# Two linear layers with adapters: the three direct adapter products with stationary weight tiles

## The chip, the core and the metric

The kernel runs on one core of a Trainium2 chip. The metric is the device time of one execution in microseconds. The engines are called TensorE (PE in the profile, its weight loads PEld), VectorE (DVE), ScalarE (ACT), GpSimd (POOL) and SyncE (SP), which issues most of the DMAs.

## The reference, cut to what matters

x is [8, 128, 512] in fp32: 8 batches of 128 tokens. Each batch has its own adapter matrix, chosen by an index.

```python
w = L0_cond_weight[itok_B_0_15]                       # one 512x512 matrix for each batch
y = einsum('bsi,boi->bso', x, w)                      # the adapter products
x = x + einsum('bsi,oi->bso', y, w_deq) + bias0       # w_deq: weight times block scales; product F
c = x @ W1.T + bias1 + 0.5 * (x @ lora_A[label]) @ lora_B.T      # product C
base = c @ W_org.T                                    # product G
q = c.mean(tokens) @ Wq.T; coeffs = softmax(q @ keys.T / sqrt(128))
delta = (coeffs * (c @ down)) @ up                    # products D and U, 8 experts
out = x + base + delta
```

## The kernel before, in words

All of it is one hand-written program: every engine has its own list of instructions, and semaphores connect them. The weights come in chunks of 512 KB (two of the four 128-row tiles of a 512x512 matrix) through eight staging buffers; SyncE issues them in the fixed order of the list `stream`. The batches are worked in two halves of four.

fp32 accuracy is reached in two ways. Most products split each operand into a high and a low part in the type fp32r, and make three passes (high by high, high by low, low by high; L691 to L693). ScalarE writes the high part by a rounding copy, and VectorE the low part by a subtraction. The other way is a plain fp32 product on unsplit operands. The adapter products of the first three batches (`DIRECT = 3`) take that way, because their operands need no splitting once they have landed.

The stages that matter here:

- **Warm-up** (L886): 11 fp32 products of a tile of zeros, 128 columns each, into bank 7, before the first load lands.
- **A(b)**, the adapter product of batch b, in two chunks. For a direct batch (L719), x's tile is stationary (128 input features by 128 tokens), and the weight moves, 512 output features wide: 4 products over the 4 input tiles. y lands in `y_bank[b % 2]` as tokens by features.
- **turn_y(b)** (L737): the next product needs y as features by tokens. ScalarE copies y to `y_tok` (`copy_y`, L342), TensorE transposes its four 128x128 blocks into `t_bank` (bank 2), ScalarE writes the high part into `y_pair` (`split_y`, L349) and VectorE the low part (a subtraction recorded at the helper's line, L482). All batches take this way.
- **F, half 0, first pair** (`stage_f0_first`): 48 passes of 256 columns over the y of batches 0 and 1, of which the first 24 use tiles 0 and 1 of the weight wd and the last 24 tiles 2 and 3. wd's tiles are first multiplied by their block scales on VectorE (`scale_wd`, L497), then split like the others. The third turn stands between the two sets of 24.
- Then A(3) and A(4), F's second pair of half 0 (batches 2 and 3), and the rest: A(5) to A(7), F of half 1, the label products (L807, 256 columns a pass), C, D, G and U, and the output. The query (L862) is a plain fp32 product with full 128x128 weights and 8 moving columns.

GpSimd waits until the third `copy_y` is done before it begins to load the label adapters. F's product waits on `y_lo` (VectorE's splits of y, counted), and on `wd_lo` (those of wd).

Of the kernel before, what the change touches and what calls it, by code (L numbers as in the profile page):

```python
# [37 lines left out]
ACT = mybir.ActivationFunctionType  # L38
AXIS_X = mybir.AxisListType.X

P = 128

def adaln_ffn_program(nc, xT, adapter_ids, labels, w0, wd, wd_scale, bias0, w1, bias1,
# [22 lines left out]
    WARM_UP = 11  # L67
# [40 lines left out]
    with ExitStack() as ctx:  # L108
# [21 lines left out]
        zeros = sb("zeros", [P, P])  # L130
# [95 lines left out]

        def half_x1(h, m):
            return x1[:, HB * h:HB * (h + 1), m, :]
# [50 lines left out]
        def _(pool):  # L279
# [8 lines left out]
            pool.wait_ge(y_copied, DIRECT)  # L288
# [14 lines left out]
        def _(act):  # L303
# [34 lines left out]
            def copy_y(b):  # L338
                act.wait_ge(a_done, CHUNKS * (b + 1))
                if b >= 2:  # L340
                    act.wait_ge(y_turned, b - 1)
                nc.scalar.activation(y_tok[b % 2][:, :], y_bank[b % 2][:, :], ACT.Copy).then_inc(y_copied, 1)  # L342

            def split_y(b):
                act.wait_ge(y_turned, b + 1)
                if b >= HB:
# [3 lines left out]
                                     t_bank[:, :].rearrange("p (k s) -> p k s", k=KT), ACT.Copy)\  # L350
# [63 lines left out]
            copy_y(0)  # L414
            split_y(0)
            copy_y(1)
            split_wd(0)
            split_wd(1)
            split_y(1)
            copy_y(2)  # L420
# [59 lines left out]
        def _(dve):  # L480
# [36 lines left out]
            def split_y(b):  # L517
                dve.wait_ge(y_hi, b + 1)
                at = (b % HB) * S
                low(y_pair[1][:, :, at:at + S], t_bank[:, :].rearrange("p (k s) -> p k s", k=KT),  # L520
# [94 lines left out]
            split_y(0)  # L615
            scale_wd(0)
# [3 lines left out]
            split_y(1)  # L620
# [66 lines left out]
        def _(pe):  # L687
# [16 lines left out]
            def stage_a(b, c, meanwhile=None):  # L704
# [3 lines left out]
                if c == 0 and b >= 2:  # L708
                    pe.wait_ge(y_copied, b - 1)
# [6 lines left out]
                for kk in range(CK):  # L716
                    k = c * CK + kk
                    if direct:
                        last = nc.tensor.matmul(y_bank[b % 2][:, :], x1[:, b, k, :],  # L719
                                                staged[n % STAGES][:, kk * FEAT:(kk + 1) * FEAT],  # L720
                                                start=k == 0, stop=k == KT - 1)
# [7 lines left out]
            def turn_y(b):  # L729

                pe.wait_ge(y_copied, b + 1)
                if b:
                    pe.wait_ge(y_lo, b)
                else:
                    pe.wait_ge(ident_ready, 1)
# [31 lines left out]
            def stage_f0_first(meanwhile):  # L767

                pe.wait_ge(y_lo, HB // 2)
                for c in range(CHUNKS):  # L770
# [3 lines left out]
                    if c == 0:  # L774
                        meanwhile()
# [109 lines left out]
            for _ in range(WARM_UP):  # L885
                nc.tensor.matmul(bank[7][:, 0:P], zeros[:, :], zeros[:, :], start=True, stop=True)  # L886
            stage_a(0, 0)
            stage_a(0, 1)
            for b in range(1, DIRECT):
                stage_a_and_turn(b)  # L890
            stage_f0_first(lambda: turn_y(DIRECT - 1))
# [68 lines left out]
```

## Time and profile before

| what | value |
|---|---|
| median of 3 runs | 159.67 us (159.4 to 159.76) |
| the profiled execution | 159.25 us, of which the span is 157.6 us |
| TensorE busy | 151.4 us, 96% of the span |
| weight loads busy | 125.9 us, 80% |
| VectorE, ScalarE, GpSimd busy | 77.0, 58.3 and 8.5 us |
| direct products (L719) | 24 passes in the trace, 11.1 us busy |
| transposes (L737) | 32 passes in the trace |

A pass begins before the one ahead of it is through, so the durations of passes overlap; what a pass costs is the distance from start to start, or a stretch of the chain divided by its passes. The span begins with the first instruction, and the time of a run holds 1.65 us more than the span.

### The profile page before, as it was taken

How to read it: one execution, taken by the hardware profiler on the slowest of the kernel's cores; microseconds unless marked ns; L12 is line 12 of the kernel's file. 1: busy time of each engine (PE TensorE's matmuls, PEld its weight loads, DVE VectorE, ACT ScalarE, POOL GpSimd, SP SyncE). 2: the span in 40 equal slices, each digit the busy share in tenths (PEclk: the TensorE clock that was granted, in tenths of full speed). 3: DMA queues.
4: the chain of work that ended last, by engine and by line, in shares of the span. 5: the costliest groups of instructions: out<-in, count | busy, mean ns of one | idle time of the engine just before them, and what ended most of it. 6: DMA issues, size and time to landing. Idle time of an engine off the chain costs nothing.

```text
span 157.6 us, 2104 instructions
## 1 busy us (share of the span) xinstructions
PE 151.4 (96%) x780; PEld 125.9 (80%) x780; DVE 77.0 (49%) x137; ACT 58.3 (37%) x111; POOL 8.5 (5%) x24
## 2 busy tenths in 40 slices
PE   6689999999999999999999999999999999999992
PEld 6535499889898888998889788778888888889892
DVE  0001799589997975756850364427344413000221
ACT  3002598496879526422901612036443200000000
POOL 2000002162240000000000000000000000000000
PEclk9999999999999999999999999999999999999999
DMA  2899999999977000000000000000000042200224
GB/s 70 271 330 421 408 403 405 397 399 308 402 221 244 0 0 0 4 0 0 0 0 0 4 0 0 0 0 0 4 0 0 0 125 75 67 4 0 67 67 133
DMA packets 10074, 19.03 MB, mean 121 GB/s; under 512 B 1360, under 2 KB 5456, under 8 KB 10064
## 3 DMA queue, kind: packets, MB, share of 16 engines
q1 hardware_dynamic: 8992, 17.57, 31.1%
q0 software_dynamic: 496, 1.05, 2.2%
q10 hardware_dynamic: 576, 0.27, 0.6%
q8 instruction: 6, 0.10, 0.3%
q14 instruction: 4, 0.03, 0.1%
HBM read 16.79 MB, written 2.10 MB: 120 GB/s over the span
## 4 chain that ended last, share of the span: by engine, by line
PE 91%; DMA 4%; SPq 2%; issue 1%; DVE 0%
PE bank L691 27%; PE bank L692 26%; PE bank L693 26%; PE bank L719 5%; DMA staged<-w 4%; PE bank L807 2%; PE bank L737 2%; PE bank L823 1%; SPq L254 1%; SPq L249 1%; PE bank L862 1%; PE bank L875 0%; DVE x L611 0%; SPq L262 0%; SPq L244 0%
## 5 line engine op out<-in xcount | busy, mean ns | idle before, releaser
L611 DVE TENSOR_TENSOR x<-bank,x 128x512 f32<-128x512 f32 (+1 forms) x9 | 5.7, 632 | 25.4 <-PE bank L693 25.4
L691 PE MATMUL bank<-y_hi,wd_hi 128*128 128x256 f32 (+1 forms) x60 | 17.8, 297 | 0.0
L692 PE MATMUL bank<-y_lo,wd_hi 128*128 128x256 f32 (+1 forms) x60 | 17.4, 290 | 0.0
L693 PE MATMUL bank<-y_hi,wd_lo 128*128 128x256 f32 (+1 forms) x60 | 17.4, 289 | 0.0
L719 PE MATMUL bank<-staged,x 128*128 128x512 f32 x24 | 11.1, 598 | 2.1 <-DMA staged<-w 2.1
L482 DVE TENSOR_TENSOR y_lo<-bank,y_hi 128x512 fp32r<-128x512 f32 x8 | 5.5, 684 | 14.5 <-ACT y_hi L349 14.5
L692 PE MATMUL bank<-x1s_lo,w_hi 128*128 128x512 f32 x32 | 12.5, 390 | 0.0
L691 PE MATMUL bank<-x1s_hi,w_hi 128*128 128x512 f32 x32 | 12.5, 390 | 0.0
L691 PEld LDWEIGHTS bank<-y_hi,wd_hi 128*128 128x128 f32 x60 | 11.4, 190 | 1.3 <-DVE y_lo L482 1.1
L693 PE MATMUL bank<-x1s_hi,w_lo 128*128 128x512 f32 x32 | 12.5, 389 | 0.0
L693 PEld LDWEIGHTS bank<-y_hi,wd_lo 128*128 128x128 f32 x60 | 11.4, 191 | 0.2
L692 PEld LDWEIGHTS bank<-y_lo,wd_hi 128*128 128x128 f32 x60 | 11.4, 191 | 0.2
L482 DVE TENSOR_TENSOR worg_lo<-staged,worg_hi 128x1024 fp32r<-128x1024 f32 x8 | 9.7, 1223 | 2.2 <-ACT worg_hi L330 1.3
L719 PEld LDWEIGHTS bank<-staged,x 128*128 128x128 f32 x24 | 4.2, 190 | 7.0 <-issue 7.0
L342 ACT ACTIVATE y_tok<-bank 128x512 f32<-128x512 f32 x8 | 4.8, 597 | 13.2 <-PE bank L719 9.6
L357 ACT ACTIVATE x1s_hi<-x 128x512 fp32r<-128x512 f32 x8 | 5.0, 630 | 9.8 <-DVE x L528 8.4
L602 DVE SCALAR_TENSOR_TENSOR c_lo<-bank,coeffs,c_hi 128x128 fp32r<-128x128 f32 x16 | 4.5, 344 | 6.4 <-ACT c_hi L410 6.4
L482 DVE TENSOR_TENSOR down_lo<-staged,down_hi 128x1024 fp32r<-128x1024 f32 x6 | 7.1, 1218 | 0.3 <-ACT down_hi L330 0.3
L693 PEld LDWEIGHTS bank<-x1s_hi,w_lo 128*128 128x128 f32 x32 | 6.0, 188 | 1.3
L692 PEld LDWEIGHTS bank<-x1s_lo,w_hi 128*128 128x128 f32 x32 | 6.0, 188 | 1.2
L692 PE MATMUL bank<-c_lo,wd_hi 128*128 128x512 f32 (+1 forms) x20 | 6.9, 347 | 0.0
L691 PE MATMUL bank<-c_hi,wd_hi 128*128 128x512 f32 (+1 forms) x20 | 6.9, 347 | 0.0
(116 smaller groups left out, 351.0 us busy)
## 6 DMA issues: line engine op xcount, KB each, us to landing
staged<-w SPq DMA_DIRECT2D x18, 512.0 KB, 9.1
x<-xT SPq DMA_DIRECT2D x7, 256.0 KB, 7.8
out<-x SPq DMA_DIRECT2D x7, 256.0 KB, 2.6
staged<-wd SPq DMA_DIRECT2D x2, 512.0 KB, 9.6
staged<-worg SPq DMA_DIRECT2D x2, 512.0 KB, 8.1
staged<-down SPq DMA_DIRECT2D x2, 512.0 KB, 7.8
staged<-up SPq DMA_DIRECT2D x2, 512.0 KB, 4.2
lora_a_sb<-lora_a POOLq DMA_DIRECT2D x8, 64.0 KB, 5.2
```

Source lines behind the costliest of these rows:

```text
L249: sp.dma_start(staged[n % STAGES][:, :], src[:, c * CCOLS:(c + 1) * CCOLS])\
L342: nc.scalar.activation(y_tok[b % 2][:, :], y_bank[b % 2][:, :], ACT.Copy).then_inc(y_copied, 1)
L357: nc.scalar.activation(by_batch(x1_pair[0][:, m, :]), half_x1(h, m), ACT.Copy).then_inc(f_hi, 1)
L482: return nc.vector.tensor_tensor(out_lo, value, f32(hi), ALU.subtract)
L602: last = nc.vector.scalar_tensor_tensor(h_of[h][1][:, t, cols], bank[group_bank[g]][:, cols], coeffs[:, t, HB * h + b:HB * h + b + 1], f32 ...
L611: nc.vector.tensor_tensor(x1_tile, by_batch(bank[at][:, :])[:, b0:b1, :], x1_tile, ALU.add)\
L691: nc.tensor.matmul(acc, s_hi, m_hi, start=first, stop=False)
L692: nc.tensor.matmul(acc, s_hi, m_lo, start=False, stop=False)
L693: return nc.tensor.matmul(acc, s_lo, m_hi, start=False, stop=last)
L719: last = nc.tensor.matmul(y_bank[b % 2][:, :], x1[:, b, k, :], staged[n % STAGES][:, kk * FEAT:(kk + 1) * FEAT], start=k == 0, stop=k == K ...
L737: last = nc.tensor.transpose(t_bank[:, k * P:(k + 1) * P], y_tok[b % 2][:, k * P:(k + 1) * P], ident[:, :])
L807: last = nc.tensor.matmul(misc_bank[:, cols], a_tile, part[:, k, cols], start=k == 0 and part is x1_pair[0], stop=k == KT - 1 and part is ...
```

## The change

The three direct products exchange their operands. A 128x128 tile of the weight is stationary now, and x's tile moves, 128 tokens wide. Each product of 512 columns becomes four of 128 columns, one for each block of output features, and y lands in `bank[b]` (banks 0, 1 and 2 for the three batches) as features by tokens. `split_y` reads it there, so the copies, the transposes and the waits for them stay only for batches 3 to 7. Since four accumulations share a bank, none of them opens it by itself: the warm-up does, with three products of zeros, 512 columns wide, one into each of the banks, and the zeros' tile is four times as wide.

The splits of y for batches 0 and 1 are put next to each other on ScalarE and VectorE, ahead of wd's. GpSimd's loads wait for the third direct product itself in place of its copy.

```diff
-    WARM_UP = 11
-        zeros = sb("zeros", [P, P])
+        zeros = sb("zeros", [P, TOK])
+        def turned_in(b):
+            return bank[b] if b < DIRECT else t_bank
...
-            pool.wait_ge(y_copied, DIRECT)
+            pool.wait_ge(a_done, CHUNKS * DIRECT)
...
             def split_y(b):
-                act.wait_ge(y_turned, b + 1)
+                if b < DIRECT:
+                    act.wait_ge(a_done, CHUNKS * (b + 1))
+                else:
+                    act.wait_ge(y_turned, b - DIRECT + 1)
...
-                                     t_bank[:, :].rearrange("p (k s) -> p k s", k=KT), ACT.Copy)\
+                                     turned_in(b)[:, :].rearrange("p (k s) -> p k s", k=KT), ACT.Copy)\
...
-            copy_y(0)
             split_y(0)
-            copy_y(1)
+            split_y(1)
             split_wd(0)
             split_wd(1)
-            split_y(1)
-            copy_y(2)
...
             split_y(0)
+            split_y(1)
             scale_wd(0)
             scale_wd(1)
             split_wd(0)
             split_wd(1)
-            split_y(1)
...
-                if c == 0 and b >= 2:
-                    pe.wait_ge(y_copied, b - 1)
+                if c == 0 and DIRECT <= b < DIRECT + 2:
+                    pe.wait_ge(y_lo, b - 1)
+                elif c == 0 and b >= DIRECT + 2:
+                    pe.wait_ge(y_copied, b - 1 - DIRECT)
...
-                        last = nc.tensor.matmul(y_bank[b % 2][:, :], x1[:, b, k, :],
-                                                staged[n % STAGES][:, kk * FEAT:(kk + 1) * FEAT],
-                                                start=k == 0, stop=k == KT - 1)
+                        for m in range(KT):
+                            at = kk * FEAT + m * P
+                            last = nc.tensor.matmul(bank[b][:, m * P:(m + 1) * P], staged[n % STAGES][:, at:at + P],
+                                                    x1[:, b, k, :], start=False, stop=k == KT - 1 and m == KT - 1)
...
-            for _ in range(WARM_UP):
-                nc.tensor.matmul(bank[7][:, 0:P], zeros[:, :], zeros[:, :], start=True, stop=True)
+            for b in range(DIRECT):
+                nc.tensor.matmul(bank[b][:, :], zeros[:, 0:P], zeros[:, :], start=True, stop=False)
             stage_a(0, 0)
             stage_a(0, 1)
             for b in range(1, DIRECT):
-                stage_a_and_turn(b)
-            stage_f0_first(lambda: turn_y(DIRECT - 1))
+                stage_a(b, 0)
+                stage_a(b, 1)
+            stage_f0_first()
```

Three places show the order. First TensorE from the start of its list to F's first passes, before (L886 is the warm-up, L719 the direct products, L737 the transposes, L691 to L693 F):

```order
L886 MATMUL bank<-zeros 128x128 x11
L719 MATMUL bank<-staged,x 128x512 x6
L737 MATMUL bank<-ident,y_tok 128x128 x4
L719 MATMUL bank<-staged,x 128x512 x4
L737 MATMUL bank<-ident,y_tok 128x128 x4
L719 MATMUL bank<-staged,x 128x512 x2
L691 MATMUL bank<-y_hi,wd_hi 128x256
L692 MATMUL bank<-y_lo,wd_hi 128x256
L693 MATMUL bank<-y_hi,wd_lo 128x256
```

And the same stretch now, with lines moved down by the new code (L889 the warm-up, L726 the direct products, L694 to L696 F):

```order
L889 MATMUL bank<-zeros 128x512 x3
L726 MATMUL bank<-x,staged 128x128 x48
L694 MATMUL bank<-y_hi,wd_hi 128x256
L695 MATMUL bank<-y_lo,wd_hi 128x256
L696 MATMUL bank<-y_hi,wd_lo 128x256
```

The twelve products of 512 columns became one block of 48 of 128 columns. The four transposes each of batches 0 and 1 are gone from between them, and those of batch 2 from the middle of F's first pair, further down.

On VectorE, the start of the list before (L482 is any subtraction that makes a low part, L497 the scaling of wd):

```order
L614 MEMSET zeros 128x128
L482 TENSOR_TENSOR y_lo<-bank,y_hi 128x4x128
L497 TENSOR_TENSOR staged<-staged,scale_sb 128x512 x2
L482 TENSOR_TENSOR wd_lo<-staged,wd_hi 128x512 x2
L482 TENSOR_TENSOR y_lo<-bank,y_hi 128x4x128
L497 TENSOR_TENSOR staged<-staged,scale_sb 128x512 x2
L482 TENSOR_TENSOR wd_lo<-staged,wd_hi 128x512 x2
L482 TENSOR_TENSOR x_lo<-x,x_hi 128x512
L482 TENSOR_TENSOR worg_lo<-staged,worg_hi 128x1024 x2
```

And now (L485 the subtraction, L500 the scaling):

```order
L617 MEMSET zeros 128x512
L485 TENSOR_TENSOR y_lo<-bank,y_hi 128x4x128 x2
L500 TENSOR_TENSOR staged<-staged,scale_sb 128x512 x2
L485 TENSOR_TENSOR wd_lo<-staged,wd_hi 128x512 x2
L500 TENSOR_TENSOR staged<-staged,scale_sb 128x512 x2
L485 TENSOR_TENSOR wd_lo<-staged,wd_hi 128x512 x2
L485 TENSOR_TENSOR x_lo<-x,x_hi 128x512
L485 TENSOR_TENSOR worg_lo<-staged,worg_hi 128x1024 x2
```

The second split of y moved from behind the first two scalings and splits of wd to a place ahead of them; what follows stands as it did.

On ScalarE, the same place before (L342 copies y, L349 rounds it, L335 rounds wd):

```order
L342 ACTIVATE y_tok<-bank 128x512
L349 ACTIVATE y_hi<-bank 128x4x128
L342 ACTIVATE y_tok<-bank 128x512
L335 ACTIVATE wd_hi<-staged 128x512 x2
L349 ACTIVATE y_hi<-bank 128x4x128
L342 ACTIVATE y_tok<-bank 128x512
L335 ACTIVATE wd_hi<-staged 128x512 x2
```

And now (L355 rounds y, L338 wd):

```order
L355 ACT_TABLE_LOAD
L355 ACTIVATE y_hi<-bank 128x4x128 x2
L338 ACTIVATE wd_hi<-staged 128x512 x4
L316 ACTIVATE x_hi<-x 128x512
L326 ACTIVATE worg_hi<-staged 128x1024 x2
```

The copies are gone, the second rounding of y moved ahead of wd's, and wd's four roundings stand together.

## Rows read from the trace of the kernel before

**Rows 1.** The page: busy time by engine, and the last chain by engine.

```profile
PE 151.4 (96%) x780; PEld 125.9 (80%) x780; DVE 77.0 (49%) x137; ACT 58.3 (37%) x111; POOL 8.5 (5%) x24
...
PE 91%; DMA 4%; SPq 2%; issue 1%; DVE 0%
```

**Rows 2.** Timeline of TensorE: start us, us, line, tiles, count [idle before, releaser].

```profile
7.74 3.67 PE L719 MATMUL bank<-staged,x 128*128 128x512 f32 x8 [1.47 <-DMA staged<-w]
12.03 1.95 PE L719 MATMUL bank<-staged,x 128*128 128x512 f32 x4 [0.63 <-DMA staged<-w]
...
18.14 1.88 PE L719 MATMUL bank<-staged,x 128*128 128x512 f32 x4
19.87 0.39 PE L691 MATMUL bank<-y_hi,wd_hi 128*128 128x256 f32 x1
```

**Rows 3.** Waits: engine, line, waited for: us, times, longest.

```profile
PE bank L719 <- DMA staged<-w: 2.1, 2, 1.5
```

**Rows 4.** Timeline of VectorE, 0 to 23 us.

```profile
0.98 0.17 DVE L614 MEMSET zeros<- 128x128 f32 x1 [0.98 <-PEq L952]
15.09 0.69 DVE L482 TENSOR_TENSOR y_lo<-bank,y_hi 128x512 fp32r<-128x512 f32 x1 [13.94 <-ACT y_hi L349]
16.53 1.29 DVE L497 TENSOR_TENSOR staged<-staged,scale_sb 128x512 f32<-128x512 f32 x2 [0.74 <-DMA staged<-wd]
17.92 1.29 DVE L482 TENSOR_TENSOR wd_lo<-staged,wd_hi 128x512 fp32r<-128x512 f32 x2
19.13 0.68 DVE L482 TENSOR_TENSOR y_lo<-bank,y_hi 128x512 fp32r<-128x512 f32 x1
19.73 1.28 DVE L497 TENSOR_TENSOR staged<-staged,scale_sb 128x512 f32<-128x512 f32 x2
21.20 1.29 DVE L482 TENSOR_TENSOR wd_lo<-staged,wd_hi 128x512 fp32r<-128x512 f32 x2 [0.19 <-ACT wd_hi L335]
```

**Rows 5.** Timeline of ScalarE, 0 to 30 us.

```profile
11.45 0.60 ACT L342 ACTIVATE y_tok<-bank 128x512 f32<-128x512 f32 x1 [7.42 <-PE bank L719]
14.46 0.60 ACT L349 ACTIVATE y_hi<-bank 128x512 fp32r<-128x512 f32 x1 [2.42 <-PE bank L737]
...
29.08 0.60 ACT L342 ACTIVATE y_tok<-bank 128x512 f32<-128x512 f32 x1 [2.08 <-PE bank L693]
```

**Rows 6.** Chain that ended last, pieces in time: start us, us, what.

```profile
18.30 1.72 PE bank L719 x4
...
23.00 0.44 PE bank L737 x4
...
44.62 1.91 PE bank L807 x16
```

**Rows 7.** Groups by form, 0 to 20 us: count, busy us, mean ns.

```profile
L719 PEld LDWEIGHTS bank<-staged,x 128*128 128x128 f32 x24 | 4.2, 190 | 7.0 <-issue 7.0
...
L737 PE MATMUL bank<-ident,y_tok 128*128 128x128 f32 x8 | 1.2, 272 | 0.0
```

**Rows 8.** Timeline of weight loads, the query.

```profile
100.41 0.99 PEld L862 LDWEIGHTS bank<-c_mean,wq_sb 128*128 128x128 f32 x8
```

**Rows 9.** Line L886 alone, one stretch: us, busy (instructions), granted clock, DMA.

```profile
1.20:6.50 5.30, 5.06 (x22) 4.77 (x22) 1.00 0.55 152
```

**Rows 10.** Line L249, the issue at 8.2 us.

```profile
L249 SPq DMA_DIRECT2D staged<-w x1: 333/333/333, 8.2 to 8.2; - x1
...
DMA to landing us min/median/max: 9.4/9.4/9.4
```

**Rows 11.** Timeline of TensorE, 26 to 33 us.

```profile
26.14 0.40 PE L691 MATMUL bank<-worg_hi,x_hi 128*128 128x512 f32 x1
...
31.84 0.39 PE L693 MATMUL bank<-down_hi,x_lo 128*128 128x512 f32 x1
32.26 0.39 PE L691 MATMUL bank<-y_hi,wd_hi 128*128 128x256 f32 x1
```

More of the change, by code:

```diff
@@ L339, in copy_y @@
                 act.wait_ge(a_done, CHUNKS * (b + 1))
-                if b >= 2:
-                    act.wait_ge(y_turned, b - 1)
+                if b >= DIRECT + 2:
+                    act.wait_ge(y_turned, b - DIRECT - 1)
                 nc.scalar.activation(y_tok[b % 2][:, :], y_bank[b % 2][:, :], ACT.Copy).then_inc(y_copied, 1)
             def split_y(b):
-                act.wait_ge(y_turned, b + 1)
+                if b < DIRECT:
+                    act.wait_ge(a_done, CHUNKS * (b + 1))
+                else:
+                    act.wait_ge(y_turned, b - DIRECT + 1)
                 if b >= HB:
@@ L519, in split_y @@
                 at = (b % HB) * S
-                low(y_pair[1][:, :, at:at + S], t_bank[:, :].rearrange("p (k s) -> p k s", k=KT),
+                low(y_pair[1][:, :, at:at + S], turned_in(b)[:, :].rearrange("p (k s) -> p k s", k=KT),
                     y_pair[0][:, :, at:at + S]).then_inc(y_lo, 1)
@@ L729, in turn_y @@
             def turn_y(b):
[L731 to L734, printed above, removed]
+                pe.wait_ge(y_copied, b - DIRECT + 1)
+                pe.wait_ge(y_lo, b)
+                if b == DIRECT:
                     pe.wait_ge(ident_ready, 1)
@@ L765, in f_tile, with stage_f0_first @@
                 return last
-            def stage_f0_first(meanwhile):
+            def stage_f0_first():
                 pe.wait_ge(y_lo, HB // 2)
@@ L773, in stage_f0_first @@
                         f_tile(0, 0, m, range(c * CK, (c + 1) * CK))
-                    if c == 0:
-                        meanwhile()
             def stage_f0_second(meanwhile):
```

## The prediction

> **What bounds the kernel now.** I read the page first: TensorE is busy for 96% of the span, and the chain that ended last lies on it for 91% [rows 1]. The DMA part of that chain, 4% of 157.6 us, is one piece near the start: TensorE has idle time ended by a landing ahead of 7.74 us and of 12.03 us [rows 2], and nowhere else [rows 3]. So the run has a part fed by loads up to 12.03 us, and a part behind it in which a microsecond saved on TensorE is saved, unless something else is late. Next I read VectorE and ScalarE up to 30 us [rows 4, 5], because they decide when the block product F of half 0 can begin. It begins at 19.87 us [rows 2], just behind VectorE's second split of y, which ends at 19.13 + 0.68 = 19.81 us [rows 4]. TensorE itself came free at about the same moment: its last four direct passes, 0.43 us each (4 in 1.72) [rows 6], start from 18.14 us [rows 2] and are through at 19.86. Two limits meet there, and the change must be read against them: what ends last at F's start, TensorE, VectorE or a load.
>
> **The cost of one pass.** An fp32 product is two passes in the trace, each with its weight load: 12 products of 512 columns are 24 passes of 0.43 us. The change issues 48 products of 128 columns, so 96 passes. If columns alone counted, 96 × 0.43/4 = 10.3 us is what 24 × 0.43 was. The question is the weight load: there are 96 in place of 24, and one takes 190 ns [rows 7], longer than the pass that must cover it. The stretch of the direct products has no row of this shape, so I bound the pass:
> - below: a transpose is a 128-column pass of fp32 with its own load, and four go in 0.44 us, 0.110 each [rows 6]; I take 0.109;
> - nearest: the query's fp32 products load full 128x128 fp32 weights too and move 8 columns. Their 8 loads take 0.99 us from first start to last end [rows 8], so (0.99 − 0.19)/7 = 0.114 from load to load. Loads alone hardly hold the pass back;
> - above: L807, 256 columns a pass with a full load each, goes at 1.91/16 = 0.119 [rows 6].
> I take 0.112, between the two rows of fp32 form, and keep 0.109 and 0.119 for the range.
>
> The warm-up shows the new form itself, 128-column fp32 passes with a load each: 4.77 us of loads lie inside 5.06 us of passes [rows 9], so there they run beside each other. The Trainium skill, page "TensorE: Matmul & The Clock Gate", section "Part 3: Packing small matmuls — row/col tiling", says that a weight load overlaps running matmuls only when its row group is a different one, and these loads fill all rows; the trace disagrees, by the two numbers just given. Rival 3 has the time that such loads would give.
>
> **The change, part by part.** First the warm-up. Its zeros grow fourfold, so a memset of 0.17 us [rows 4] becomes at most 0.68, and TensorE starts by 1.7 us. Three products of 512 columns are 1536 columns against 11 × 128 = 1408, so 5.06 us [rows 9] becomes 5.5, over by 7.3 us. The first load ends TensorE's wait at 7.74 [rows 2], so this costs nothing; were it to run past 7.74, product 0's slack would still take 0.6 us of it.
>
> Product 0: 32 passes × 0.112 = 3.6 us from 7.74, through at 11.4 us, while the next load ends TensorE's wait at 12.03 (at the upper bound 3.8 us, 11.6). The transposes of products 0 and 1, 0.44 us each [rows 6], stood behind 12.03 us and go, but not all of that comes back.
>
> Product 1: from 12.03 us, 0.07 for the first pass (the first four took 1.95 = 0.60 + 3 × 0.45 [rows 2], longer by that than three gaps of 0.43), and 31 × 0.112: the last pass starts at 15.57. Then 0.27 us until it is out (a 128-column pass [rows 7]); 0.04 until ScalarE starts (7.74 + 3.67 = 11.41 to 11.45 [rows 2, 5]); 0.63 from ScalarE's y_hi to VectorE's y_lo (14.46 to 15.09 [rows 4, 5]). So y_lo starts at 16.51. The change moves this split ahead of wd's scaling on VectorE. Behind it there now stand two scalings and two splits of wd, for which F's first half waits. They start 0.60 after y_lo (19.13 to 19.73 [rows 4]), at 17.11 in place of 16.53, and take the same 2.68 us to the end of wd's low part (16.53 to 17.92 + 1.29 [rows 4]): 19.79, and 0.06 more to TensorE (19.81 to 19.87): F may start at 19.85 us. On ScalarE the splits no longer stand behind copies of y (0.60 us each [rows 5]), so it is not later.
>
> Product 2, meanwhile: its second chunk is issued at 8.2 us and lands 9.4 later, at 17.6 [rows 10]; with 0.1 to start, 0.07 and 16 × 0.112 it is through at 19.6. So TensorE is 0.26 us earlier than 19.86, and VectorE takes it: F's start moves from 19.87 to 19.85, a gain of 0.02 us. VectorE ends last there, and the load is the next limit.
>
> F's first half is 48 passes with the third transpose in their middle, 0.44 us [rows 6], which goes. The second 24 need VectorE's next four operations. These ended at 21.20 + 1.29 = 22.49 [rows 4]; their chain starts 0.60 behind the last wd split, at 19.7 as before (19.73), and TensorE asks at 19.85 + 24 × 0.119 = 22.7: hidden, with 0.2 us to spare. So the 0.44 us comes off in full.
>
> Further on, TensorE waits 0.2 us ahead of F's second half (0.42 between starts where passes of 512 columns have 0.23 [rows 11]), for the y of product 3. That y comes from TensorE itself, by a copy for which ScalarE waited 2.08 us [rows 5], so this wait moves along. Sum: 0.02 + 0.44 = 0.46 us. By the bounds of the pass: 0.109 gives 0.09 more at F's start, 0.55; 0.119 puts F at 20.07, 0.20 late, which leaves 0.24.
>
> Against the profiled execution, 159.25 us (157.6 of span and 1.65 around it), that is 158.79. The runs shown have a median of 159.67, 0.42 above it, so I predict 159.67 − 0.46 = 159.2 us.
>
> **Rivals.**
> 1. The pass goes at L807's pace or a little above, and the gain shrinks to 0.24 us or less: 159.4 to 159.7. For it: the 190 ns load; against it: both rows of fp32 form. 17%.
> 2. The gain is given back further on: F's second half starts when VectorE and ScalarE allow, not when TensorE does: 159.6 us. For it: the wait of 0.2 us stands there already [rows 11]. Against it: ScalarE's idle 2.08 us ahead of that chain. 10%.
> 3. Slower: the weight loads are not covered. Place: products 1 and 2, where TensorE, not the load, then ends last. At a pass of 0.19 us (a load's whole time) product 0 ends at 13.8, product 1 at 19.9, product 2 at 26.0, and F starts 6.1 us late: 159.67 + 6.1 − 0.44 = 165.3; with load and pass one after the other, 0.30 us, F starts 16.7 us late: 175.9. It decides from 0.127 us a pass, where 31 × (0.127 − 0.112) is the 0.46 us; at 0.14 it gives 160.1. Against it is the overlap in the warm-up. 10%, of it 1% for the last. The page of the skill named above is the rule behind that 1%.
> 4. The changed warm-up leaves the array slow. In it a 128-column pass takes (5.06 − 0.43)/21 = 0.22 us [rows 9] where a transpose later takes 0.110, though the granted clock is given as 1.00 there. If product 0 ran at 0.22, it would end at 14.8 and all behind it would be 2.7 us late: 161.9. Against it: the warm-up has no fewer columns than before, and a shorter pause behind it. 3%.
>
> **How the numbers follow.** My forecast, a gain between 0.32 and 0.6 us, has 60%. What a measurement of this kernel can tell from no change is about 0.2%, 0.32 us; so the forecast is faster, rivals 1 and 2 are within (27%), rivals 3 and 4 are slower (13%). The forecast's own range is 159.05 to 159.35. To hold 8 in 10 it reaches over rivals 1 and 2 and the near end of rival 3, and a little below the forecast, for a pass that costs less than any row shows: 158.85 to 159.85.
>
> **What would show it.** In the changed profile: 96 direct passes, a product's 32 in about 3.6 us; F's first pass near 19.85 us, held by VectorE's wd_lo and not by the direct product; no transpose before product 3's; the first pass of product 3 near 25.7 us in place of 26.14 [rows 11], F's second half near 31.8 in place of 32.26. I am wrong on the pass if the 32 take over 3.9 us, on VectorE's queue if F waits for a load, and on what lies behind if product 3 is early and F's second half is not.

## The result, and the profile after

The changed kernel takes 158.41 us (median of 19 runs, 158.23 to 160.04). Beside it the kernel before took 158.93 us (19 runs, 158.59 to 162.25), among them the three known at first. The ratio is 0.9963, with a 95% interval from 0.9945 to 0.9981: 0.59 us faster, clear of no change. It is taken from the runs that lie within 1.5% of the fastest of their kernel (a run above that is called slow), and so it is not the quotient of the medians, which are 0.52 us apart. I had forecast 0.46 us faster at 159.2 us, in a range from 158.85 to 159.85. The direction came, and a gain of about that size, though only about half of it, as the runs below show, by the way that I had forecast. The time itself lies below the range.

The profiled execution takes 158.69 us, with a span of 157.0 us (before 159.25 and 157.6). First the page, as in [rows 1]:

```profile
PE 151.4 (96%) x824; PEld 128.3 (82%) x824; DVE 77.4 (49%) x137; ACT 57.0 (36%) x108; POOL 8.5 (5%) x24
...
PE 87%; DMA 6%; SPq 4%; issue 1%; DVE 0%
```

TensorE's busy time is what it was, with 44 passes and 44 loads more. Its timeline, to be read against [rows 2, 11], with the first passes of F (19.70), of product 3 (25.52) and of F's second half (31.65):

```profile
1.60 5.49 PE L889 MATMUL bank<-zeros 128*128 128x512 f32 x6 [1.60 <-DVE zeros L617]
7.74 3.81 PE L726 MATMUL bank<-x,staged 128*128 128x128 f32 x32 [0.64 <-DMA staged<-w]
11.80 5.60 PE L726 MATMUL bank<-x,staged 128*128 128x128 f32 x48 [0.25 <-DMA staged<-w]
17.60 2.02 PE L726 MATMUL bank<-x,staged 128*128 128x128 f32 x16 [0.21 <-DMA staged<-w]
19.70 0.36 PE L694 MATMUL bank<-y_hi,wd_hi 128*128 128x256 f32 x1
...
25.52 0.40 PE L694 MATMUL bank<-worg_hi,x_hi 128*128 128x512 f32 x1
...
31.65 0.39 PE L694 MATMUL bank<-y_hi,wd_hi 128*128 128x256 f32 x1
```

And VectorE around F's start, against [rows 4]:

```profile
16.27 0.69 DVE L485 TENSOR_TENSOR y_lo<-bank,y_hi 128x512 fp32r<-128x512 f32 x1 [3.37 <-ACT y_hi L355]
16.88 1.28 DVE L500 TENSOR_TENSOR staged<-staged,scale_sb 128x512 f32<-128x512 f32 x2
18.26 1.29 DVE L485 TENSOR_TENSOR wd_lo<-staged,wd_hi 128x512 fp32r<-128x512 f32 x2
19.47 1.29 DVE L500 TENSOR_TENSOR staged<-staged,scale_sb 128x512 f32<-128x512 f32 x2
```

The 32 passes of product 0 take 3.81 us, 0.114 each once the last one's 0.27 is taken off (forecast 0.112). The second split of y (16.27) now stands ahead of the scalings, which begin at 16.88; before, they began at 16.53. F's first pass comes 0.17 us earlier and product 3's 0.62 us earlier than before. But product 1 itself began 0.23 us earlier, at 11.80 in place of 12.03, because its load landed earlier, and that is no work of the change. From product 1's first pass to F's it takes 7.90 us, where it took 7.84; from F's to product 3's 5.82, where it took 6.27; from there to F's second half 6.13, where it took 6.12. From F's second half to the end of the span it takes 125.3 us in both. So the traces alone say 0.06 us lost ahead of F, 0.45 won in F, nothing given back behind it: about 0.39 us.

### The profile page after: what moved, and what is told of

Same layout as the page of the kernel before. It is cut to its first block, busy times and chain, and to the rows that moved or that the text cites. A ratio compares the mean times of both kernels' runs of the same rounds, so it can differ in the third digit from the quotient of the medians.

```text
span 157.0 us, 2183 instructions
## 1 busy us (share of the span) xinstructions
PE 151.4 (96%) x824; PEld 128.3 (82%) x824; DVE 77.4 (49%) x137; ACT 57.0 (36%) x108; POOL 8.5 (5%) x24
## 4 chain that ended last, share of the span: by engine, by line
PE 87%; DMA 6%; SPq 4%; issue 1%; DVE 0%
PE bank L694 27%; PE bank L695 26%; PE bank L696 26%; DMA staged<-w 6%; PE bank L810 2%; SPq L252 2%; PE bank L742 1%; PE bank L726 1%; PE bank L826 1%; SPq L257 1%; PE bank L865 1%; SPq L247 0%; SPq L265 0%; PE bank L878 0%; DVE x L614 0%
## 5 line engine op out<-in xcount | busy, mean ns | idle before, releaser
L694 PE MATMUL bank<-y_hi,wd_hi 128*128 128x256 f32 (+1 forms) x60 | 17.7, 296 | 0.1
L696 PE MATMUL bank<-y_hi,wd_lo 128*128 128x256 f32 (+1 forms) x60 | 17.4, 290 | 0.0
L726 PEld LDWEIGHTS bank<-x,staged 128*128 128x128 f32 x96 | 10.9, 192 | 3.0 <-issue 3.0
L485 DVE TENSOR_TENSOR y_lo<-bank,y_hi 128x512 fp32r<-128x512 f32 x8 | 5.5, 686 | 14.6 <-ACT y_hi L355 14.6
L726 PE MATMUL bank<-x,staged 128*128 128x128 f32 x96 | 11.4, 277 | 1.1 <-DMA staged<-w 1.1
L694 PE MATMUL bank<-x1s_hi,w_hi 128*128 128x512 f32 x32 | 12.5, 390 | 0.0
L696 PE MATMUL bank<-x1s_hi,w_lo 128*128 128x512 f32 x32 | 12.5, 390 | 0.0
L694 PEld LDWEIGHTS bank<-y_hi,wd_hi 128*128 128x128 f32 x60 | 11.4, 191 | 0.9 <-DVE y_lo L485 0.5
L696 PEld LDWEIGHTS bank<-y_hi,wd_lo 128*128 128x128 f32 x60 | 11.5, 191 | 0.2
L485 DVE TENSOR_TENSOR worg_lo<-staged,worg_hi 128x1024 fp32r<-128x1024 f32 x8 | 9.7, 1223 | 2.2 <-ACT worg_hi L333 1.3
L355 ACT ACTIVATE y_hi<-bank 128x512 fp32r<-128x512 f32 x8 | 4.7, 588 | 12.0 <-PE bank L726 11.0
L485 DVE TENSOR_TENSOR down_lo<-staged,down_hi 128x1024 fp32r<-128x1024 f32 x6 | 7.1, 1220 | 0.3 <-ACT down_hi L333 0.3
L696 PEld LDWEIGHTS bank<-x1s_hi,w_lo 128*128 128x128 f32 x32 | 6.0, 188 | 1.3
L889 PE MATMUL bank<-zeros 128*128 128x512 f32 x6 | 5.5, 1088 | 1.6 <-DVE zeros L617 1.6
```

The lines of the kernel that those rows point to most:

```text
L355: nc.scalar.activation(y_pair[0][:, :, at:at + S], turned_in(b)[:, :].rearrange("p (k s) -> p k s", k=KT), ACT.Copy)\
L485: return nc.vector.tensor_tensor(out_lo, value, f32(hi), ALU.subtract)
L694: nc.tensor.matmul(acc, s_hi, m_hi, start=first, stop=False)
L696: return nc.tensor.matmul(acc, s_lo, m_hi, start=False, stop=last)
L726: last = nc.tensor.matmul(bank[b][:, m * P:(m + 1) * P], staged[n % STAGES][:, at:at + P], x1[:, b, k, :], start=False, stop=k == KT - 1 a ...
L889: nc.tensor.matmul(bank[b][:, :], zeros[:, 0:P], zeros[:, :], start=True, stop=False)
```

## The experiments

Every set of kernels ran beside runs of the kernel before, sets 2 to 5 each on a chip of its own. These times fall into groups, which matter for what follows, so the table counts them.

| kernel | runs | median us | below 159.2 | 159.2 to 160.5 | above 160.5 | median of those below 159.2 |
|---|---|---|---|---|---|---|
| set 1: the kernel before | 19 | 158.93 | 10 | 8 | 1 | 158.68 |
| changed kernel | 19 | 158.41 | 18 | 1 | 0 | 158.41 |
| set 2: the kernel before | 35 | 160.14 | 9 | 11 | 15 | 158.71 |
| the kernel before, again | 12 | 159.99 | 4 | 3 | 5 | 158.69 |
| before_warm13 | 13 | 159.36 | 6 | 4 | 3 | 158.65 |
| third_only | 12 | 158.54 | 9 | 2 | 1 | 158.34 |
| two_only | 12 | 158.84 | 9 | 1 | 2 | 158.74 |
| set 3: the kernel before | 29 | 159.44 | 14 | 12 | 3 | 158.71 |
| changed kernel, again | 12 | 158.45 | 11 | 1 | 0 | 158.43 |
| before_warm18 | 12 | 158.74 | 11 | 1 | 0 | 158.73 |
| after_warm4 | 12 | 158.50 | 12 | 0 | 0 | 158.50 |
| after_warm_short | 6 | 160.83 | 0 | 1 | 5 | - |
| set 4: the kernel before | 28 | 159.80 | 11 | 7 | 10 | 158.70 |
| old_order | 9 | 158.49 | 5 | 3 | 1 | 158.31 |
| scale_first | 12 | 158.46 | 9 | 2 | 1 | 158.34 |
| combined | 12 | 159.12 | 6 | 2 | 4 | 158.23 |
| set 5: the kernel before | 29 | 159.81 | 11 | 13 | 5 | 158.73 |
| before_pool_early | 12 | 158.78 | 8 | 4 | 0 | 158.63 |
| before_both | 12 | 158.70 | 10 | 2 | 0 | 158.63 |
| combined_pool | 12 | 158.19 | 10 | 2 | 0 | 158.18 |

**1. What spreads the times of the kernel before.** The first kernel is the one before, again; the second has two more products of zeros in its warm-up:

```diff
-    WARM_UP = 11
+    WARM_UP = 13
```

> The kernel before, unchanged, for a second profile of it and more of its times. Theory (the base was high): the three times known at first, 159.4 to 159.76 us, were from the upper part of a spread that every session shows; the times now lie between 158.6 and 159.9 us with a median near 158.9, and the ratio is 1.000. Rival (that session was slower as a whole): all times now lie within 0.2 us of 158.7. In the profile F's first pass follows VectorE's second split of y by 0.06 us, and everything behind it stands at the same distance as in the first profile, so that a slower execution differs ahead of F only.

> The kernel before with 13 products of zeros in the warm-up in place of 11, so that it ends near 7.1 us (as in the changed kernel) and not at 6.3. Theory C (the upper times of the kernel before come from a clock of TensorE that is still low when product 0 begins, after a pause of 1.4 us): they go, median 158.65 us, ratio 0.998. Theory L (they come from loads that land later in some executions): same spread as before, ratio 1.000. In the second case the changed kernel's longer warm-up has no part in its gain.

The times of the unchanged kernel lay from 158.58 to 166.39, wider still than the first theory had it, and the spread shows within one set of runs, so the rival (one slow session) falls. Two products more did not settle it: 6 of 13 below 159.2, where the kernel before had 9 of 35, and a median of 159.36 in place of theory C's 158.65. The new profile of the kernel before, of an execution of 158.58 us, shows what is missing in a low time:

```profile
7.69 5.64 PE L719 MATMUL bank<-staged,x 128*128 128x512 f32 x12 [1.43 <-DMA staged<-w]
...
19.17 0.38 PE L691 MATMUL bank<-y_hi,wd_hi 128*128 128x256 f32 x1
```

Products 0 and 1 run on without the wait of 0.63 us that the first profile has between them [rows 2], and F begins at 19.17 us in place of 19.87. From there on all distances are as in the first profile: 6.27 us to product 3, 6.12 to F's second half, 125.3 to the end. So these 0.70 us are those between the two executions, 158.58 and 159.25: first loads that came later.

The second kernel's profile caught an execution of 163.82 us, and with it two more causes. TensorE by stretches (length, then PE, PEld, DVE, ACT, POOL busy with their instructions; PEclk is the granted clock), and two of the waits between 36 and 50 us:

```profile
core 0: us, PE busy (x) PEld busy (x) DVE busy (x) ACT busy (x) POOL busy (x), PEclk, DMA share, GB/s
1.20:5.91 4.71, 4.71 (x26) 4.52 (x26) 0.00 (x0) 1.28 (x1) 0.63 (x5) 1.00 0.56 117
5.91:7.88 1.97, 0.01 (x1) 0.00 (x0) 0.00 (x0) 0.00 (x0) 0.00 (x0) 1.00 0.97 337
7.88:11.29 3.41, 3.35 (x4) 1.50 (x5) 0.00 (x0) 0.00 (x0) 0.00 (x0) 0.50 1.01 404
11.29:14.80 3.51, 3.51 (x9) 1.47 (x8) 0.00 (x0) 0.60 (x1) 0.00 (x0) 1.00 1.03 411
...
POOL lora_a_sb L292 <- issue: 11.9, 5, 3.0
ACT lora_a_parts L365 <- DMA lora_a_sb<-lora_a: 4.1, 1, 4.1
```

The other cause is the wait of 4.1 us: ScalarE waits for a label adapter, one of GpSimd's chain of loads. From F's second half to the end it takes 129.0 us in this profile, in place of 125.3.

**2. A longer warm-up, and a shorter one.**

```diff
-    WARM_UP = 11                       # before_warm18
+    WARM_UP = 18
```
```diff
+            nc.tensor.matmul(bank[7][:, :], zeros[:, 0:P], zeros[:, :], start=True, stop=True)   # after_warm4
```
```diff
-                nc.tensor.matmul(bank[b][:, :], zeros[:, 0:P], zeros[:, :], start=True, stop=False)
+                nc.tensor.matmul(bank[b][:, 0:P], zeros[:, 0:P], zeros[:, 0:P], start=True, stop=False)   # after_warm_short
```

> The changed kernel, unchanged, beside the other kernels of this set. Theory C (what spreads the times is TensorE's granted clock, which in some executions falls back to the lower level when the pause between the warm-up and product 0 is long, so that product 0 goes at half pace): its warm-up ends later and leaves a shorter pause, so its times are mostly within 0.3 us of 158.3, and few lie above 159, where the kernel before has about half of them there. Theory L (late loads): as many of its times lie above as of the kernel before.

> The kernel before with 18 products of zeros in the warm-up in place of 11. Theory C: where the clock rises at about 4.5 us the warm-up now runs to 6.7 us and not to 5.3, where it rises at 6.8 it runs to 7.9 us, which product 0's slack covers; the upper times become rare, the median comes to 158.6 to 158.8 us, and against it the changed kernel is worth the 0.35 to 0.5 us of the sum alone. Theory L: the spread stays as it is, median as that of the kernel before on this chip.

> The changed kernel with a fourth product of zeros, 512 columns, into bank 7. Theory C: the pause ahead of product 0 is shorter again (1.1 us where the clock rises early, in place of 1.9), so the times lie closer together than those of the changed kernel, all within 0.5 us of 158.3; median 158.3 us. Theory L: no difference from the changed kernel, upper times as often.

> The changed kernel with the three opening products of zeros 128 columns wide in place of 512, so that the warm-up is over near 3 us. Theory C: the clock is at the lower level when product 0 begins in every execution; its passes go at 0.21 us and not at 0.112 for 3 us or more, product 0 ends near 13 us, F begins 0.9 to 1.7 us later, and the median is 159.3 to 160 us. Theory L: the length of the warm-up does not matter, 158.4 us.

With 18 products the kernel before has 11 of 12 times from 158.59 to 158.85, where 15 of 29 runs of the kernel before in the same set lie above 159.2. The changed kernel has one of 12 there, and with a fourth product none. That product draws the times together (158.26 to 159.00) but does not lower them: the median is 158.50, where I had expected 158.3.

How much of the spread is the clock's can be counted, since from set 2 on the mean granted clock of every execution is on record. Of 133 executions of the kernel before, 84 lie above 159.2 us, and 61 of these have a mean of 0.990 or less; of the 49 below, none has (0.997 or more). Of 24 executions with 18 products (here and in part 5) none has it, of the changed kernel's 31 none, of the 13 with 13 products two. So theory C holds for most of the upper times, and theory L, as the whole cause, falls. The other 23 are not explained by a fall of the clock that the record shows. Nor does the fall alone say how far above 159.2 an execution lies: 32 of the 46 up to 160.5 have it, and 29 of the 38 above.

The short warm-up shows the price of an array that is not warm: 160.83 us, 2.4 more than the changed kernel, and more than my 159.3 to 160. Its passes of product 0:

```profile
7.50:13.60 6.10, 6.10 (x28) 6.10 (x29) 0.00 (x0) 0.00 (x0) 0.00 (x0) 1.00 1.00 363
13.60:16.00 2.40, 2.40 (x24) 2.40 (x23) 0.69 (x1) 0.60 (x1) 0.00 (x0) 1.00 1.03 420
```

28 passes in 6.10 us are 0.22 each, 24 in 2.40 are 0.10 (those that reach over the edges counted); the granted clock is given as 1.00 in both stretches, and the rise at 13.6 us is the first change that this trace records. The warm-up's own passes in [rows 9] have the same 0.22 beside the same 1.00. So where no change of the clock has been recorded yet, the pace of passes tells the level, and not that column. The Trainium skill, page "TensorE: Matmul & The Clock Gate", section "Part 1: The HAM clock gate (the "warmup" mystery)", says that the lower level is the default and that activity releases it. These rows agree: with a short warm-up product 0 began at 0.22 a pass, and with the long one at 0.114.

Against before_warm18, whose times are nearly undisturbed, the changed kernel is 158.74 − 158.45 = 0.29 us faster (medians of 12), below the 0.35 to 0.5 that I had expected of this pair. The groups below 159.2 say the same: 158.68 to 158.73 for the kernel before in five sets, 158.41 and 158.43 for the changed one. So of the measured 0.59 us about 0.3 is the sum's part, and the rest is that fewer executions of the changed kernel fall into the upper groups (1 of 19 beside 9 of 19 in set 1).

**3. Which transposes pay.** One kernel turns product 2 alone (into bank 3), the other products 0 and 1 alone; the remaining ones keep copy and transposes. The first keeps the order of before on ScalarE and VectorE, the second has the changed one. Both warm up with as many columns as before (1408), in products of 512 and of 128 columns. The edit, cut:

```diff
     DIRECT = 3
+    TURNED = {2: 3}            # third_only; two_only: {0: 0, 1: 1}
...
-                    if direct:
+                    if direct and b not in TURNED:
+                        last = nc.tensor.matmul(y_bank[b % 2][:, :], x1[:, b, k, :],
+                                                staged[n % STAGES][:, kk * FEAT:(kk + 1) * FEAT], start=k == 0, stop=k == KT - 1)
+                    elif direct:
```

> Only product 2 comes out turned (into bank 3); products 0 and 1 keep their copies and transposes, and ScalarE and VectorE keep the order of before. Theory (the transposes inside F's first pair are the gain, at 0.44 us): product 2 takes 3.65 us in place of 3.43, so F begins 0.1 to 0.2 us later, near 20.0 us, F's first pair takes 5.8 us in place of 6.3, and the sum is 0.25 to 0.35 us faster, ratio 0.998. Rival (each turn is worth the same third of the gain of 0.59 us): 0.2 us faster, with F's beginning 0.2 us earlier.

> Products 0 and 1 come out turned, with the new order of the splits; product 2 keeps its copy and its transposes in the middle of F's first pair. Theory (what goes ahead of F is taken by VectorE's queue): F begins at 19.7 to 19.85 us in place of 19.87, its first pair takes 6.3 us as before, gain 0.02 to 0.2 us, ratio 0.999 to 1.000. Rival (each turn is worth a third of 0.59 us): 0.4 us faster, ratio 0.9975.

TensorE of the first of them, with the passes of product 2, and the first passes of F and of product 3:

```profile
11.47 1.96 PE L739 MATMUL bank<-staged,x 128*128 128x512 f32 x4 [0.27 <-DMA staged<-w]
...
15.42 1.95 PE L745 MATMUL bank<-x,staged 128*128 128x128 f32 x16
...
17.64 1.95 PE L745 MATMUL bank<-x,staged 128*128 128x128 f32 x16
19.35 0.36 PE L707 MATMUL bank<-y_hi,wd_hi 128*128 128x256 f32 x1
...
25.18 0.40 PE L707 MATMUL bank<-worg_hi,x_hi 128*128 128x512 f32 x1
```

The rows are of the kernel that turns product 2 alone. It has the whole gain by itself: 158.34 us in the group below 159.2, and 5.83 us from F's first pass to product 3's. The kernel that turns products 0 and 1 alone has 158.74 there, which is no gain. Its profile was caught with a clock that fell during product 0, so F's start in it (20.67) says nothing; its pair of F took 26.92 − 20.67 = 6.25 us, as before. The ratios, which take in most of the upper times, do not tell the two apart: 0.9947 (0.9905 to 0.999) and 0.995 (0.991 to 0.999), both beyond what either theory gave, because only 3 of 12 executions of either lie above 159.2 where 26 of 35 of the kernel before do; why so few is not shown, though their warm-up begins 0.4 us later, at 1.60. So it is by the group below 159.2 and by the distances in the traces that the rival, a third of the gain for each turn, falls.

**4. F's start.** In the changed kernel F's first weight load begins 0.12 us after wd_lo's end (18.26 + 1.29 = 19.55); in the kernel before it began 0.05 after y_lo's (19.81):

```profile
19.86 0.19 PEld L691 LDWEIGHTS bank<-y_hi,wd_hi 128*128 128x128 f32 x1 [0.68 <-DVE y_lo L482]
```

```profile
19.67 0.19 PEld L694 LDWEIGHTS bank<-y_hi,wd_hi 128*128 128x128 f32 x1 [0.24 <-issue]
```

F's first weight load has two waits, y_lo and wd_lo. The first fence is of the kernel before: the load itself is released by VectorE. In the second, of the changed kernel, it shows "issue": the load itself waited for nothing. My reading is that its last wait, for wd_lo, stood in an instruction of its own ahead of it. So I swapped the two lines:

```diff
-                pe.wait_ge(y_lo, HB // 2)
                 for c in range(CHUNKS):
                     pe.wait_ge(wd_lo, CK * (c + 1))
+                    if c == 0:
+                        pe.wait_ge(y_lo, HB // 2)
```

> The changed kernel with the two waits ahead of F's first pass written in the other order, wd_lo first and then y_lo. Theory W (of two waits of one instruction, the one written last stands in an instruction of its own ahead of the weight load, and to leave from there takes longer than to leave from the weight load): F's first weight load begins 0.05 to 0.06 us after the end of wd_lo, as it did after y_lo in the kernel before, and not 0.12; F's first pass stands 7.95 us behind the landing of product 1's first chunk, and not 8.04. Rival (an array that has run empty takes longer to begin): 0.12 us and 8.04 as in the changed kernel.

```profile
19.78 1.29 DVE L485 TENSOR_TENSOR wd_lo<-staged,wd_hi 128x512 fp32r<-128x512 f32 x2
```

```profile
21.13 0.19 PEld L694 LDWEIGHTS bank<-y_hi,wd_hi 128*128 128x128 f32 x1 [0.62 <-DVE wd_lo L485]
```

wd_lo ends at 19.78 + 1.29 = 21.07, and the weight load begins at 21.13, released by VectorE. So the load left 0.06 us after VectorE's end in place of 0.12, with an array that had run empty in both, as theory W has it; the two kernels below agree, with 0.06 where y_lo comes last (20.48 to 20.54 in the old order) and 0.11 where wd_lo does (19.41 to 19.52 with the scalings first). That the difference is an instruction of its own stays a reading. The clock fell in this execution too (160.18 us), so the distance to product 1's landing cannot be compared.

Then the order on VectorE, once as before and once with only the two scalings ahead of the second split of y:

```diff
             split_y(0)
-            split_y(1)
             scale_wd(0)
             scale_wd(1)
+            split_y(1)                  # scale_first
             split_wd(0)
             split_wd(1)
+            split_y(1)                  # old_order, in place of the line above; on ScalarE likewise
```

> The changed kernel with the order of before on ScalarE and VectorE: the second split of y behind the first two scalings and splits of wd. Theory Q (VectorE's queue takes the gain ahead of F): the scalings begin when wd's first chunk lands, the split of y ends near the same place, F's first pass stands 7.9 us behind the landing of product 1's first chunk in place of 8.04, a gain of 0.1 us, which is hardly to be told in the times. Rival (the new order is needed, since y's split behind wd's would be late): F 0.5 us later, near 8.5.

> The changed kernel with only the two scalings of wd moved ahead of the second split of y on VectorE, where VectorE waits idle in the changed kernel until y is out. Theory Q: F's first pass stands 7.85 us behind the landing of product 1's first chunk in place of 8.04, and product 2's last pass ends last beside it; 0.15 to 0.2 us faster than the changed kernel, median 158.2 to 158.3 us. Rival (the load of product 2's second chunk sets F's start, whatever VectorE does): F within 0.05 us of 8.04, no gain.

VectorE and TensorE of the kernel with the scalings first, and TensorE in the old order:

```profile
16.30 1.29 DVE L500 TENSOR_TENSOR staged<-staged,scale_sb 128x512 f32<-128x512 f32 x2 [3.61 <-DMA staged<-wd]
17.52 0.68 DVE L485 TENSOR_TENSOR y_lo<-bank,y_hi 128x512 fp32r<-128x512 f32 x1
18.12 1.29 DVE L485 TENSOR_TENSOR wd_lo<-staged,wd_hi 128x512 fp32r<-128x512 f32 x2
...
11.82 5.60 PE L726 MATMUL bank<-x,staged 128*128 128x128 f32 x48 [0.48 <-DMA staged<-w]
...
19.55 0.36 PE L694 MATMUL bank<-y_hi,wd_hi 128*128 128x256 f32 x1
```

```profile
12.76 5.60 PE L726 MATMUL bank<-x,staged 128*128 128x128 f32 x48 [0.45 <-DMA staged<-w]
...
20.54 0.38 PE L694 MATMUL bank<-y_hi,wd_hi 128*128 128x256 f32 x1
```

From product 1's first pass to F's it takes 19.55 − 11.82 = 7.73 us with the scalings first, and 20.54 − 12.76 = 7.78 in the old order; the changed kernel has 7.90. Both gains came out about as expected, 0.17 and 0.12 us in one profile each (a second profile of the changed kernel has 7.91), and so the reordering in the change costs about a tenth of a microsecond where it was made. The medians, 158.46 and 158.49 in a set with many upper times, cannot tell either from the changed kernel; their groups below 159.2 are 0.1 us lower (158.34 and 158.31 against 158.41 and 158.43).

**5. A combined kernel, and GpSimd's loads.** It has the fourth product of zeros, the scalings first, and the later of two waits in the weight load itself, in F and in the direct products:

> The changed kernel with a fourth product of zeros, the two scalings ahead of the second split of y, and the later of two waits in the weight load itself, ahead of F and of each direct chunk. Theories C, Q and W together: product 1 begins 0.05 to 0.06 us behind its landing in place of 0.14, F's first pass stands 7.75 us behind it in place of 8.04, times close together, median 158.1 to 158.3 us, ratio 0.993 to 0.996. Rival: the parts stand in for each other behind product 2's load, F at 7.95 and a median of 158.4 us.

F came earlier (18.78 us, the earliest of all profiles), but the median was 159.12 us, where I had expected 158.1 to 158.3, and six of 12 times lay above 159.2, one of them with the fall of the clock. In its profile ScalarE waits 1.5 us for a label adapter, the wait that was 4.1 us in part 1, and from F's second half to the end it takes 126.4 us. In all profiles but these two that stretch takes 125.3 to 125.4. GpSimd reads a label, issues a load, and goes on to the next; the starts of its issues lie 3.3 to 4.8 us apart in that execution of 163.82 us:

```profile
28.21 0.67 POOL L292 DMA_DIRECT2D lora_a_sb<-lora_a  x1 [26.25 <-issue]
32.98 0.53 POOL L292 DMA_DIRECT2D lora_a_sb<-lora_a  x1 [4.09 <-issue]
36.32 0.54 POOL L292 DMA_DIRECT2D lora_a_sb<-lora_a  x1 [2.81 <-issue]
39.82 0.53 POOL L292 DMA_DIRECT2D lora_a_sb<-lora_a  x1 [2.96 <-issue]
```

So three more kernels let that chain begin earlier:

```diff
-            pool.wait_ge(y_copied, DIRECT)             # before; a_done, CHUNKS * DIRECT in the changed kernel
+            pool.wait_ge(a_done, CHUNKS * (DIRECT - 1))
```

> The kernel before; GpSimd waits only for the second direct product (a_done 4) and not for the third copy of y, so its chain of label loads begins some 4 us earlier. Theory D (times above 160.5 us come from label adapters that land after ScalarE asks for them, by up to 4.1 us in the profile of the kernel with 13 products of zeros; the times from 159.3 to 160.2 come from the clock): times above 160.5 go, those from 159.3 to 160.2 stay as often as before, lowest times as before within 0.2 us. Rival (all upper times come from the clock): the spread stays as it was.

> The kernel before with 18 products of zeros and with GpSimd's earlier start. Theory C and D together: nearly all times within 0.4 us of 158.7. If upper times remain there is a third cause, which stays open.

> The combined kernel (fourth product of zeros, scalings first, later wait in the weight load) with GpSimd waiting for the second direct product alone. Theory D: the combined kernel's F began earlier, but in its profile the label products stood 13.2 us behind F's second half in place of 12.2, as ScalarE waited 1.5 us for a label adapter; with the earlier chain that wait goes and the times come to 158.0 to 158.3 us with few above, ratio 0.993 to 0.996. Rival (the upper times of the combined kernel have another cause): median above 158.6 us again.

Nothing of the kernel before with the early chain lies above 160.5 us (0 of 12, beside 5 of 29), while four of 12 still lie from 159.2 to 160.5, three of them with the fall of the clock; with both, ten of 12 lie below 159.2. That is what theory D asked for, but it does not prove it: 12 executions without one above 160.5 would come by chance about one time in six, and with 18 products and the late chain there was none above 160.5 either (0 of 12, beside 3 of 29). The two upper times of the kernel with both, 159.28 and 159.89, have a mean clock of 1.00, so a third cause remains. The combined kernel with the early chain comes to 158.19 us, ratio 0.9928 with an interval from 0.9896 to 0.996, faster than the kernel before; its group below 159.2, 158.18, is about 0.24 us below that of the changed kernel in sets 1 and 3. Its rows:

```profile
span 156.5 us, 2187 instructions
...
1.60 5.49 PE L890 MATMUL bank<-zeros 128*128 128x512 f32 x6 [1.60 <-DVE zeros L617]
6.88 1.39 PE L891 MATMUL bank<-zeros 128*128 128x512 f32 x2
8.11 11.21 PE L726 MATMUL bank<-x,staged 128*128 128x128 f32 x96
19.20 0.39 PE L694 MATMUL bank<-y_hi,wd_hi 128*128 128x256 f32 x1
...
25.05 0.40 PE L694 MATMUL bank<-worg_hi,x_hi 128*128 128x512 f32 x1
```

The warm-up ends at 6.88 + 1.39 = 8.27 us, and product 0 begins at 8.11, so there is no pause between them. All 96 direct passes run without a wait for a load (one row, 11.21 us), and product 3 begins at 25.05 us, where the changed kernel has 25.52.

## Why the prediction was right and wrong

**Right: the pass.** 0.112 forecast, 0.114 measured, with 96 weight loads of 190 ns beside them. Rivals 1 and 3 fall. The Trainium skill, page "TensorE: Matmul & The Clock Gate", section "Part 3: Packing small matmuls — row/col tiling", says that a weight load overlaps running matmuls only when its row group is a different one. That does not hold in this trace: with load and pass one after the other, at the 0.30 us of rival 3, the 32 passes of product 0 would have taken 9.6 us (an estimate), and they took 3.81.

**Right: where the gain is.** The third transpose in the middle of F, 0.44 forecast and 0.45 measured; the kernel that turns product 2 alone has the whole gain. The first two are taken by the loads and by VectorE's queue, as the prediction had it: from product 0's first pass to F's it took 11.48 us in the profile of the kernel before whose passes ran on without a wait for loads, and 11.47 in that of the changed kernel with a fourth product of zeros, where they did so too. Nothing was given back behind F (rival 2 falls).

**Mis-sized: F's start.** The sum had 0.02 us won there; the traces have 0.06 lost. Of these 0.08 the wait explains 0.06: I took the 0.06 us from VectorE's end to F's start out of [rows 2, 4], where the last wait was y_lo. In the changed kernel the last wait is wd_lo, and it takes 0.12 to the weight load. The term was a row of another wait. With it the traces' sum is 0.39; the undisturbed times show 0.27 to 0.30, and what takes the last 0.1 us is not shown.

**Wrong: the base, and with it the time.** "The runs shown have a median of 159.67, 0.42 above it, so I predict 159.67 − 0.46 = 159.2 us" is the step that failed. All three runs shown lay in an upper group of the kernel's times; ten of the 19 lie below 159, around 158.68. From there, 158.68 − 0.46 would have been 158.22, and with the measured 0.3 it is the 158.4 that came. The profiled execution, 159.25 us, was no better base: its product 1 began at 12.03 us behind a wait for its load, where the second profile of the same kernel has no such wait and F 0.70 us earlier. I had read that wait as fixed.

**Wrong: rival 4, by its sign.** I asked whether the changed warm-up would leave the array slow, and gave it 3%. The price was right (2.7 us forecast for a product 0 at half pace, 2.4 measured with the short warm-up), and the row that should have warned me was there: the pause of 1.47 us ahead of product 0 [rows 2]. It is the warm-up of before that more often leaves the array slow (61 of 133 executions show a fall of the clock), and the changed one, which ends at 7.1 us in place of 6.3 in the two profiles, does so less often (none of 31). That is the part of the gain that no sum of mine held, and that my 0.46 us lies near the measured 0.59 is luck: a sum that was too large stood beside a part that it did not have. The edit on GpSimd's wait had no term at all; two profiles show that its chain of loads can set the time, but no run shows what this edit alone is worth.

**Open.** The clock's part in the upper times is counted (61 of 84, at least: a mean of 1.00 does not exclude a low level ahead of the first recorded change). How the rest divides among late label loads, late first loads and a further cause is not, as only profiled executions show it. Each of the three named causes is shown in at least one profile; that an edit makes it rarer is shown for the clock alone, and argued, on 12 executions, for the label loads.

## What to carry to other kernels

Before a small change is put against a time, look at how the times spread: three runs of one group are no base, and a change of 0.3 us can be hidden or doubled by how often an execution falls into another group. Where two limits meet, as TensorE, VectorE and the loads did ahead of F, count a saving only behind the place where they meet. Let a warm-up run up to the first real work: here the one that ended 1.4 us or more ahead of it left the clock to fall in many executions, and those that ended later in few or none.

## What the runs showed of the hardware that was not expected

- The clock can fall right after a warm-up that was long enough to raise it: idle from 5.91 us, granted 0.50 from 7.88 to 11.29 (the kernel with 13 products).
- Of two waits ahead of one weight load, the last to come costs differently by the order in which they are written: 0.11 to 0.12 us to the load when it is the one written last, 0.05 to 0.06 when it is the one written first.
- Full 128x128 fp32 weight loads of 190 ns each do not hold back passes of 128 columns: 0.114 us from pass to pass, with one load for each.
